# Three stages in one block, and layer-norm rows turned by transposing DMAs

## The chip, the cores and the metric

The kernel runs on all 8 cores of one Trainium2 chip. Each core takes one half (2048 rows) of one of the four sequences and writes its own rows of the output; the cores exchange nothing. The metric is the device time of the slowest core, in microseconds (us). The profile shows the slowest core of one execution, core 5.

On a core, TensorE (PE) multiplies, VectorE (DVE), ScalarE (ACT) and GpSimd (POOL) work elementwise, and SyncE (SP) issues nearly all DMAs, in program order. Every engine works through its own list of instructions and waits on semaphores.

## The reference

```python
x = L0_attn_x                                   # (4, 4096, 4096)
# attention, 8 heads of 64
qk = x @ Wqk_w.T + Wqk_b ; v = x @ Wv_w.T + Wv_b
attn = softmax(q k^T) / sqrt(512)
x2 = layernorm(x + (attn v) @ Wo_w.T + Wo_b)
# base layer and 8 low-rank experts, the 2 best of a softmax router
base = x2 @ W_base.T + b_base                   # 4096 x 4096
h = (x2 @ A_stack) * combine                    # rank 16 per expert
out = layernorm(x2 + base + 2 * h @ B_stack)
```

## The kernel before

Matmuls are bf16, sums are fp32. Four pieces follow one another, each in a block of its own that ends with all engines meeting; constants are loaded in a first block.

**Projections** (`stage_qkv`, L74). Twelve steps of 512 tokens, each of eight groups `n` of four 128-row slices of x. SP loads x (1 MiB), POOL casts it into `xbf`, PE multiplies, ACT and DVE move the results into `kT`, `qT` and `V`. The last step makes only V.

**Attention** (`stage_attn`, L261). 32 units (8 heads by 4 groups of 512 queries) of 16 steps. Per step PE does two score matmuls by keys (`by_keys`), two score matmuls by queries (`use`), of which DVE takes row maxima (L493), and two for the product with V. The maxima are wanted one unit ahead, so PE first issues 21 scores by queries with nothing beside them. Meanwhile SP and POOL bring in Wo and turn the base weights into bf16 chunks in DRAM (`load_wf`, `store_wb`), nine loads per unit.

**The middle** (`stage_of`, L548, first half). For each of 16 tiles `t` of 128 rows and 8 column blocks `c`: PE forms four matmuls of Wo (`piece`) and a fifth that adds the bias `bo` through a two-row operand (`ones2`); DVE adds the residual `xt` (L865) and takes statistics (L869); ACT normalises into `xn` (L979). PE transposes `xn` (`turn`), ACT copies it from PSUM to `x2t` (L961), PE multiplies `x2t` with the router and the A matrices (`ranks`), DVE forms the gates (`gate_a`, `gate_b`). POOL adds the base bias to the rows (`xr`, L738). SP loads three tiles ahead (`load_xo`) and stores both `xr` (to `x2r_d`) and `x2t` (to `x2T_d`).

**The base layer** (same block, second half; called F below). 20 steps `s`, each one 512-column block of the base weights over the tiles then active (`active[s]`, up to eight, one PSUM bank each). `FIRST` sets in which step a pair of tiles starts; each stays eight steps. In a step PE begins every tile with 4 slices of 128 (`begin` waits until DVE has emptied that tile's bank), goes on over 24 slices for all tiles, and ends each tile with 4 slices and the low-rank product (`ranked`): five matmuls. DVE then does two instructions per tile:

```python
dve.tensor_tensor(r, pf[t][:], r, ALU.add).then_inc(f_r, 1)                       # L939
dve.bn_stats(fst6[:, 48 * t + 6 * c:48 * t + 6 * c + 6], r).then_inc(f_st, 1)     # L941
```

After a tile's eighth step DVE and ACT normalise one half each and ACT stores it. SP loads the weight chunks (512 KB, ring of 8) and, when tiles end, the next tiles' `x2T` and rows.

Of the kernel before, what the change touches and what calls it, by code (L numbers as in the profile page):

```python
# [31 lines left out]
def chunks(t, c):  # L32
    return t.ap().rearrange("p (c n) -> p c n", c=c)
# [7 lines left out]

# [20 lines left out]
def load_consts(nc, K):  # L64
    s_const = nc.alloc_semaphore("s_const")
    with nc.Block() as blk:
        @blk.sync
        def _(sp):
            for n, (dst, src) in enumerate(K["const_loads"]):
                sp.dma_start(dst[:], src.ap()).then_inc(s_const, 16)  # L70
            sp.wait_ge(s_const, 16 * len(K["const_loads"]))


def stage_qkv(nc, K):  # L74

    kT, V, qT = K["kT"], K["V"], K["qT"]
    x_r = dram_chunks(K["x_in"])  # L80
    w_r = [dram_chunks(K[n]) for n in ("wkT", "wqT", "wvT")]
    xbf = [K["OT"][:, i * T:i * T + T] for i in range(4)]
# [14 lines left out]
    d_b = nc.alloc_semaphore("p_db")  # L97
    d_bo = nc.alloc_semaphore("p_dbo")
    s_bo = nc.alloc_semaphore("p_bo")
    with ExitStack() as st:  # L100
        sb = lambda n, sh, dt: st.enter_context(nc.sbuf_tensor(n, sh, dt))
        w1 = sb("w1_bf", [128, 32 * 512], BF16)
        w2 = sb("w2_bf", [128, 32 * 512], BF16)
        xstg = [sb("xstg%d" % i, [128, 2048], F32) for i in range(3)]
        wstg = [sb("wstg%d" % i, [128, 512], F32) for i in range(2)]
        vstg = [V[:, i * 4096:i * 4096 + 4096].bitcast(F32) for i in range(6)]
        bvb = sb("bvb", [128, 512], F32)
        bof = wstg[0][0:32, 0:128]
        bo2 = [wstg[1][0:32, i * 64:i * 64 + 64].bitcast(BF16) for i in range(2)]
        bank = [st.enter_context(nc.psum_tensor("pp%d" % i, [128, 512], F32)) for i in range(8)]  # L110
        with nc.Block() as blk:
            @blk.sync
            def _(sp):
                def load_w(w):

                    wait_pos(sp, s_wc, w - 5)
                    g = w // 2
                    sp.dma_start(vstg[w % 6].rearrange("p (c n) -> p c n", c=4), w_r[w % 2][:, 4 * g:4 * g + 4, :]
                                 ).then_inc(d_w.sem(w), 16)

# [140 lines left out]
def stage_attn(nc, K):  # L261
# [28 lines left out]
    def ring_turn(u):  # L290
        return 33 * u - 4 if u else 0
# [260 lines left out]

# [580 lines left out]
```

## Time and profile before

| | us |
|---|---|
| median of 3 runs (lowest, highest) | 2634.89 (2587.35, 2817.92) |
| the profiled execution's own time | 2595.55 |
| its span, core 5 | 2594.0 |
| spans of all cores | 2576.3 to 2594.0 |

| engine | busy us | share |
|---|---|---|
| PE | 2412.5 | 93% |
| DVE | 1098.9 | 42% |
| ACT | 841.5 | 32% |
| POOL | 575.2 | 22% |

Busy time of PE is an upper bound on its work, since matmuls overlap: a 128x512 matmul shows some 380 ns, while many in a row start one every 216 ns. The stages lie at about 0 to 600 us (projections), 600 to 1326 (attention), 1326 to 1643 (middle) and 1643 to 2594 (F). The chain of waits that ended last, where it lists the longest shares, names PE first and then the DMA from `x2t` to `x2T_d`.

### The profile page before, as it was taken

The page shows a single profiled execution, that of the slowest core. Times are in us where ns is not written, and L with a number is a line of the kernel's source. Part 1 is how long each engine was busy: PE and PEld are TensorE (multiplying, and loading weights), DVE is VectorE, ACT ScalarE, POOL GpSimd, SP SyncE. Part 2 cuts the span into 40 slices and gives each one's busy share as a digit, 9 for nine tenths or more (in the row PEclk, how much of TensorE's full clock was granted, in tenths as well). Part 3 has the DMA queues.
Part 4 walks back from the last instruction along what each step waited for, and adds up shares of the span by engine and source line. Part 5 has one row for each costly group of instructions (what it writes and reads, how often), then busy time and mean ns, then how long its engine had stood idle before and what let it go on. Part 6 is the DMA issues. An engine that isn't in the chain of part 4 may idle for free. (4 is left out here: it accounts for less than half of the span.)

```text
span 2594.0 us, 36216 instructions; the slowest of 8 cores (2576.3 to 2594.0 us)
## 1 busy us (share of the span) xinstructions
PE 2412.5 (93%) x11664; PEld 1104.2 (43%) x11664; DVE 1098.9 (42%) x1413; ACT 841.5 (32%) x1443; POOL 575.2 (22%) x504
## 2 busy tenths in 40 slices
PE   5999999997999999999978787989999889999996
PEld 2344444442444444444424444434444334444442
DVE  1101200006999999999947675211111312111123
ACT  0000100001888888888855554000000100000012
POOL 1232243435223333333325455000000000000000
PEclk9999999997999999999988898999999999999998
DMA  8945777654355555555577779952222878222247
GB/s 271 285 148 189 243 217 222 198 180 107 107 167 168 173 168 170 171 171 167 175 217 266 259 260 290 299 165 73 73 74 73 267 239 288 73 73 74 74 154 268
DMA packets 176808, 470.62 MB, mean 181 GB/s; under 512 B 15698, under 2 KB 24050, under 8 KB 163442
## 3 DMA queue, kind: packets, MB, share of 16 engines
q1 hardware_dynamic: 170868, 426.36, 53.3%
q10 hardware_dynamic: 5760, 41.95, 4.3%
q8 instruction: 103, 1.69, 0.3%
q14 instruction: 77, 0.63, 0.1%
HBM read 359.17 MB, written 100.68 MB: 177 GB/s over the span
## 5 line engine op out<-in xcount | busy, mean ns | idle before, releaser
L493 DVE TENSOR_REDUCE racc<-sS 128x1 f32<-128x1024 f32 x512 | 615.4, 1223 | 45.6 <-PE sS L29 30.1
L537 ACT ACTIVATE probs<-rb 128x512 bf16<-128x512 f32 x1024 | 543.8, 597 | 74.2 <-PE rb L29 72.6
L29 PE MATMUL of<-xt,wo_bf 128*128 128x512 bf16 x2048 | 518.6, 381 | 10.5 <-DMA xt<-wbb_d 9.3
L29 PE MATMUL pp<-OT,w_bf 128*128 128x512 bf16 x1536 | 358.3, 386 | 37.5 <-DVE w_bf L212 37.5
L29 PE MATMUL rb<-qe,kTa 128*128 128x512 bf16 x1024 | 320.1, 380 | 14.4 <-ACT probs L537 10.9
L29 PE MATMUL sS<-kTa,qm 128*128 128x512 bf16 x1024 | 311.4, 387 | 13.6 <-DVE racc L493 6.5
L29 PE MATMUL of<-xt,xr 128*128 128x512 bf16 x1024 | 294.7, 382 | 17.6 <-DMA xt<-wbb_d 16.5
L29 PEld LDWEIGHTS of<-xt,wo_bf 128*128 128x128 bf16 x2048 | 200.8, 98 | 255.1 <-issue 18.7
L29 PE MATMUL a<-probs,V 128*128 128x512 bf16 x1024 | 299.0, 379 | 0.2 <-ACT probs L537 0.2
L29 PE MATMUL of<-xt,x2t 128*128 128x512 bf16 x1024 | 291.7, 383 | 3.3 <-DVE xn L939 2.3
L1014 ACT ACTIVATE small<-small,epsc 128x1 f32<-128x1 f32 x16 | 4.7, 295 | 892.8 <-DVE small L946 881.7
L152 POOL CAST OT<-xstg 128x2048 bf16<-128x2048 f32 x96 | 182.0, 1896 | 398.7 <-PE pp L29 272.3
L939 DVE TENSOR_TENSOR bBb<-of,bBb 128x512 bf16<-128x512 f32 x32 | 21.7, 677 | 560.9 <-PE of L29 560.9
L398 POOL CAST wb<-wf 128x512 bf16<-128x512 f32 x256 | 156.7, 613 | 415.8 <-DMA wf<-wbT 412.3
L29 PEld LDWEIGHTS pp<-OT,w_bf 128*128 128x128 bf16 x1536 | 151.9, 99 | 226.6 <-issue 52.3
L29 PE MATMUL pp<-w_bf,OT 128*128 128x512 bf16 x1024 | 238.0, 379 | 0.0
L29 PEld LDWEIGHTS rb<-qe,kTa 128*128 128x128 bf16 x1024 | 100.0, 98 | 168.1 <-issue 68.4
L256 ACT ACTIVATE wo_bf<-pp,bk_sb 128x512 bf16<-128x512 f32 x32 | 21.6, 687 | 436.7 <-PE pp L29 436.7
L738 POOL TENSOR_TENSOR xr<-xn,bBb 128x1024 bf16<-128x1024 bf16 x64 | 134.8, 2140 | 126.6 <-DMA x2r_d<-xr 115.7
L29 PEld LDWEIGHTS of<-xt,xr 128*128 128x128 bf16 x1024 | 100.3, 98 | 141.2 <-issue 23.0
L29 PE MATMUL of<-wo_bf,OT 128*128 128x512 bf16 x512 | 149.4, 419 | 9.4 <-DVE xt L865 4.2
L29 PEld LDWEIGHTS of<-xt,x2t 128*128 128x128 bf16 x1024 | 100.8, 99 | 128.6 <-issue 12.0
(91 smaller groups left out, 1525.9 us busy)
## 6 DMA issues: line engine op xcount, KB each, us to landing
xstg<-xrot SPq DMA_DIRECT2D x96, 1024.0 KB, 6.8
xt<-wbb_d SPq DMA_DIRECT2D x160, 512.0 KB, 3.8
wf<-wbT SPq DMA_DIRECT2D x256, 256.0 KB, 3.2
wbb_d<-wb SPq DMA_DIRECT2D x128, 256.0 KB, 3.4
xt<-xrow SPq DMA_DIRECT2D x16, 2048.0 KB, 11.0
x2r_d<-xr SPq DMA_DIRECT2D x16, 1024.0 KB, 14.2
x2T_d<-x2t SPq DMA_DIRECT2D x16, 1024.0 KB, 15.5
out<-xt ACTq DMA_DIRECT2D x16, 1024.0 KB, 9.2
```

The lines of the kernel that those rows point to most:

```text
L29: return pe.matmul(o, l, r, start=st, stop=sp, skip_group_check=True)
L152: pool.tensor_copy(xbf[n % 4], xstg[n % 3][:]).then_inc(s_xc, 1)
L256: act.activation(dst, bank[o][:], AF.Identity, bias=b[:, m:m + 1]).then_inc(s_eva, 1)
L398: pool.tensor_copy(wb[m % 2][:, (n % 2) * 512:(n % 2) * 512 + 512], wf[n % 2][:]).then_inc(s_wc, 1)
L493: dve.reduce_max(a[:, c:c + 1], S[i % 2][:], AX.X, negate=True).then_inc(s_sr, 1)
L537: act.activation(probs[s % 6][:, k * 512:k * 512 + 512], R[r % NE][:], AF.Exp).then_inc(s_exp, 1)
L738: pool.tensor_tensor(xr[t % 2][:, cols], xn[t % 3][:, cols], bBb[:, cols], ALU.add).then_inc(s_xr, 1)
L939: dve.tensor_tensor(r, pf[t][:], r, ALU.add).then_inc(f_r, 1)
L1014: act.activation(v[:, 0:1], m[:, 1:2], AF.Ln, bias=epsc[:]).then_inc(f_ln, 1)
```

## The change

1. **One block.** All on-chip data lie in one array `arena`, all PSUM in `acc`, at fixed offsets; each stage returns one function per engine, and these are called one after the other in a single block. Where stages shared a barrier there are now semaphore waits. Constants are loaded behind the first x and weights.
2. **Early starts.** 18 of the 21 leading scores stand between the last eight groups of the projections (`tensor_early`), with their loads and fills. During the last units of attention SP issues two residual tiles, the output bias `boB` as 128 equal rows, and the A matrices (`prefetch`).
3. **Bias.** `bo` is added by POOL to the loaded residual in fp32 (`bias`), no longer by a matmul. The base bias is no longer added to the stored rows; in F, DVE adds it to PSUM, one more instruction per tile and step.
4. **Transposes.** `x2t` comes from `xn` by a transposing DMA inside SBUF; `x2T_d` is gone, and the tiles' transposed forms for F are read from the stored rows by transposing DMAs. Three tiles (13 to 15) stay in SBUF and are neither stored nor loaded again.
5. **F's plan.** Tiles start singly (`FIRST` per tile, order `TILE`), the weight ring has 6 chunks instead of 8.

```diff
+        with nc.Block() as blk:
+            @blk.sync
+            def _(sp):
+                q_sync(sp, a_sync_early)
+                a_sync(sp)
+                o_sync(sp)
...
+    def tensor_early(pe, g):
+        if g >= 2:
+            for i in range(3 * (g - 2), 3 * (g - 2) + 3):
+                score(pe, i)
...
-    FIRST = [0, 0, 2, 3, 9, 10, 11, 12]
-    NR = 8
+TILE = [0, 1, 2, 15, 14, 13, 3, 4, 5, 6, 7, 8, 9, 10, 11, 12]
+KEPT = (3, 4, 5)
+FIRST = [0, 0, 0, 1, 1, 2, 3, 3, 9, 9, 9, 10, 10, 11, 12, 12]
+NR = 6
...
+    def prefetch(sp, u):
+        if u == 27:
+            sp.wait_ge(K["a_rb"], ring(16 * 26 - 1, 1) + 1)
+            load_xo(sp, 0)
+        if u == 29:
+            sp.wait_ge(K["a_rb"], ring(16 * 28 - 1, 1) + 1)
+            load_xo(sp, 1)
+        if u == 31:
...
+            sp.dma_start(boB, K["c_boB"].ap()).then_inc(d_bo, 16)
+            sp.wait_ge(K["a_rb"], ring(16 * 30 - 1, 1) + 1)
+            for n in range(4):
+                wait_pos(sp, s_arc, n)
+                sp.dma_start(chunks(arst, 8), ar_r[:, 8 * n:8 * n + 8, :]).then_inc(d_ar, 16)
...
+        def load_x(q, f):
+            sp.dma_start_transpose(chunks(x2T[q % 8][:, f * 2048:f * 2048 + 2048], 16),
+                                   x2r_d.ap()[TILE[q], :, f * 2048:f * 2048 + 2048]
+                                   ).then_inc(d_x[2 * (q % 8) + f], 16)
...
+        def turn(t):
+            wait_pos(sp, s_ar, t - 2)
+            sp.dma_start_transpose(chunks(x2t[t % 3], 32), xn[t % 3]).then_inc(d_xt.sem(t), 16)
+        for t in range(NT - 3):
+            sp.wait_ge(s_xn, t + 1)
...
+            turn(t)
+            load_xo(sp, t + 3)
+            sp.dma_start(x2r_d.ap()[t, :, :], xn[t % 3]).then_inc(d_xr.sem(t), 16)
...
+    def gpsimd(pool):
+        for n in range(4):
+            pool.wait_ge(d_ar, 16 * n + 16)
+            pool.tensor_copy(ar_bf[:, n * 1088:n * 1088 + 1088], arst).then_inc(s_arc, 1)
+        for t in range(2):
+            bias(pool, t)
...
-                    mm(pe, po[n % 3][:], K["ones2"][:], bo2[:, c * 512:c * 512 + 512],
-                       False, True).then_inc(s_po, 1)
...
+                dve.tensor_tensor(pf[j], pf[j], bBc[s % 2], ALU.add).then_inc(f_b, 1)
...
+                dve.wait_ge(f_b, n + 1)
+                dve.tensor_tensor(r, pf[j], r, ALU.add).then_inc(f_r, 1)
+                dve.wait_ge(f_r, n + 1)
+                dve.bn_stats(fst6[:, 48 * j + 6 * c:48 * j + 6 * c + 6], r).then_inc(f_st, 1)
```

Two places where the order of instructions changes are spoken of below. The first is SP at the end of the middle. Before, each tile has a load of the residual (L652, three tiles ahead), the store of its rows (L705) and the store of its transposed form (L707); weights (L657) and half tiles for F (L662) follow:

```order
L652 DMA xt<-xrow 128x4096
L705 DMA x2r_d<-xr 128x4096
L707 DMA x2T_d<-x2t 128x4096
L705 DMA x2r_d<-xr 128x4096
L707 DMA x2T_d<-x2t 128x4096
L657 DMA xt<-wbb_d 128x2048 x4
L705 DMA x2r_d<-xr 128x4096
L707 DMA x2T_d<-x2t 128x4096
L657 DMA xt<-wbb_d 128x2048 x4
L662 DMA wo_bf<-x2T_d 128x2048 x6
```

Now each tile has its transposing DMA (L699) ahead of the load (L649) and the store (L708); the six transposes of half tiles from DRAM (L678) stand ahead of the last tile's own transpose:

```order
L649 DMA arena<-xrow 128x4096
L708 DMA x2r_d<-arena 128x4096
L699 DMA_TRANSPOSE arena<-arena 128x32x128
L673 DMA arena<-wbb_d 128x2048 x4
L699 DMA_TRANSPOSE arena<-arena 128x32x128
L683 DMA arena<-x2r_d 128x4096 x2
L678 DMA_TRANSPOSE arena<-x2r_d 128x16x128 x6
L699 DMA_TRANSPOSE arena<-arena 128x32x128
```

A tile still has three transfers, one of them of another kind. The second place is DVE in F; here its last step, with two tiles that end. Before, a sum and statistics for each tile:

```order
L939 TENSOR_TENSOR xn<-of,xn 128x512
L941 BN_STATS small<-xn 128x6
L946 BN_AGGR small<-small 128x2
L939 TENSOR_TENSOR OT<-of,OT 128x512
L941 BN_STATS small<-OT 128x6
L946 BN_AGGR small<-small 128x2
```

Now two sums and statistics, and it is the second sum (L960) that PE's next `begin` waits for:

```order
L953 TENSOR_TENSOR acc<-acc,arena 128x512
L960 TENSOR_TENSOR arena<-acc,arena 128x512
L962 BN_STATS arena<-arena 128x6
L967 BN_AGGR arena<-arena 128x2
L953 TENSOR_TENSOR acc<-acc,arena 128x512
L960 TENSOR_TENSOR arena<-acc,arena 128x512
L962 BN_STATS arena<-arena 128x6
L967 BN_AGGR arena<-arena 128x2
```

DVE's list in F is longer by one instruction for each tile and step, 128 in all.

## Rows read from the trace of the kernel before

**Rows 1.** Chain that ended last, by line: each step's share of the span.

```profile
PE of L29 33%; DMA x2T_d<-x2t 4%; DMA xt<-wbb_d 3%; DVE xt L865 1%; DMA xt<-xrow 1%; SPq L662 1%; DMA x2t<-arT 1%; ACT x2t L961 1%; DVE small L941 0%; DVE xn L939 0%; SPq L667 0%; PE of L763 0%; DVE small L869 0%; DVE bBb L939 0%; ACT xn L979 0%
```

**Rows 2.** Windows: from:to, length, busy by engine (instructions), PEclk, DMA share, GB/s.

```profile
0.00:110.00 110.00, 72.51 (x291) 30.16 (x292) 21.32 (x19) 6.35 (x9) 22.93 (x16) 0.94 0.92 283
...
640.00:1326.00 686.00, 672.89 (x3141) 301.09 (x3138) 608.42 (x613) 606.89 (x1143) 211.77 (x313) 1.00 0.53 163
...
1339.00:1595.00 256.00, 214.94 (x1543) 120.44 (x1541) 195.57 (x370) 130.22 (x145) 129.60 (x64) 0.91 0.81 264
...
1704.00:2010.00 306.00, 305.90 (x1410) 138.32 (x1411) 49.31 (x76) 0.00 (x0) 0.00 (x0) 0.99 0.26 78
2010.00:2170.00 160.00, 140.51 (x622) 61.12 (x621) 44.05 (x64) 24.72 (x40) 0.00 (x0) 0.95 0.81 259
2170.00:2530.00 360.00, 360.00 (x1668) 162.91 (x1666) 69.10 (x107) 9.82 (x18) 0.00 (x0) 1.00 0.35 109
```

**Rows 3.** SP's timeline at the start: start, length, line, DMA.

```profile
6.21 0.38 SPq L131 DMA_DIRECT2D xstg<-xrot  x1
```

**Rows 4.** Timeline of PE and DVE from projections to attention; brackets: idle before, releaser.

```profile
569.63 30.38 PE L29 MATMUL pp<-w_bf,OT 128*128 128x512 bf16 x140
606.49 1.86 PE L29 MATMUL sS<-kTa,qm 128*128 128x512 bf16 x4 [6.48 <-DMA qm<-qT]
...
633.87 1.01 PE L29 MATMUL rb<-qe,kTa 128*128 128x512 bf16 x2 [2.16 <-ACT qe L508]
...
607.61 4.85 DVE L493 TENSOR_REDUCE racc<-sS 128x1 f32<-128x1024 f32 x4 [2.12 <-PE sS L29]
```

**Rows 5.** Timeline of PE, SP and DVE from attention to the middle.

```profile
1324.75 0.59 PE L29 MATMUL a<-probs,V 128*128 128x512 bf16 x2 [0.23 <-ACT probs L537]
...
1321.04 4.19 SPq L342 DMA_DIRECT2D wbb_d<-wb  x2
...
1338.91 0.69 DVE L865 TENSOR_TENSOR xt<-of,xt 128x512 f32<-128x512 f32 x1 [5.21 <-PE of L29]
```

**Rows 6.** Waits of SP's queue: line and releaser, us in total, times, longest.

```profile
SPq L354 <- PE rb L29: 119.6, 30, 13.9
```

**Rows 7.** Groups by line and shape: busy us, mean ns of one, idle before.

```profile
L738 POOL TENSOR_TENSOR xr<-xn,bBb 128x1024 bf16<-128x1024 bf16 x64 | 134.8, 2140 | 126.6 <-DMA x2r_d<-xr 115.7 <-DMA bBb<-c_bB 11.0
...
L869 DVE BATCH_NORM_STATS2 small<-xt 128x6 f32<-128x512 f32 x128 | 88.9, 694 | 14.2 <-DVE xt L865 2.4
L865 DVE TENSOR_TENSOR xt<-of,xt 128x512 f32<-128x512 f32 x128 | 86.6, 677 | 41.7 <-PE of L29 38.2 <-DMA xt<-xrow 2.9 <-issue 0.2
```

**Rows 8.** DVE's timeline, the middle's last tile: its first sum and its closing instruction.

```profile
1579.88 0.63 DVE L865 TENSOR_TENSOR xt<-of,xt 128x512 f32<-128x512 f32 x1
...
1594.52 0.37 DVE L874 BATCH_NORM_AGGREGATE small<-small 128x2 f32<-128x48 f32 x1 [0.17 <-DVE small L869]
```

**Rows 9.** DMA issues: queue, count, KB each, median us from issue to landing.

```profile
x2T_d<-x2t SPq DMA_DIRECT2D x16, 1024.0 KB, 15.5
...
kTa<-wo_bf SPq DMA_DIRECT2D x8, 512.0 KB, 8.6
...
qm<-qT SPq DMA_DIRECT2D x32, 64.0 KB, 2.0
```

**Rows 10.** PE's timeline: F's first low-rank products and its last one.

```profile
1642.64 0.81 PE L29 MATMUL of<-OT,hsT 128*128 128x512 bf16 x3 [0.58 <-DVE hsT L904]
...
2575.54 0.38 PE L29 MATMUL of<-OT,hsT 128*128 128x512 bf16 x1
```

**Rows 11.** Timeline of DVE and PE at the end of an eight-tile step of F.

```profile
1839.59 0.69 DVE L939 TENSOR_TENSOR bBb<-of,bBb 128x512 bf16<-128x512 f32 x1 [45.78 <-PE of L29]
1840.39 0.69 DVE L941 BATCH_NORM_STATS2 small<-bBb 128x6 f32<-128x512 bf16 x1
...
1849.32 0.68 DVE L939 TENSOR_TENSOR OT<-of,OT 128x512 bf16<-128x512 f32 x1
...
1846.88 3.62 PE L29 MATMUL of<-xt,wo_bf 128*128 128x512 bf16 x16
```

More of the change, by code:

```diff
@@ new lines, in scalar @@
+    def scalar(act):
+        done = 0
+        act.wait_ge(d_c, 16 * len(K["const_loads"]))
+        for i in range(len(STEPS)):
+            kind, tok = STEPS[i]
+            for o in range(8 if kind == "KQ" else 4 if kind == "KV" else 0):
+                m = o % 4
+                if o < 7:
+                    act.wait_ge(s_po, done + o + 1)
+                else:
+                    act.wait_ge(s_mm, 8 * i + 8)
+                if o < 4:
+                    dst, b = kT[:, m * NK + tok:m * NK + tok + 512], K["bk_sb"]
+                else:
+                    dst, b = qT[:, m * T + tok:m * T + tok + 512], K["bq_sb"]
+                act.activation(dst, bank[o], AF.Identity, bias=b[:, m:m + 1]).then_inc(s_eva, 1)
+            done += 3 if kind == "V" else 7
@@ L265, in stage_attn @@
     LEAD = 4
-    NE = 3
+    EARLY = 18
     d_k = Ring(nc, "a_dk", 8)
@@ L284, in stage_attn @@
     s_ot = nc.alloc_semaphore("a_ot")
-    def ring(s, k):
-        return 2 * s + k + 1 + min(NU - 1, (s + 2) // 16)
-    def ring_turn(u):
-        return 33 * u - 4 if u else 0
     def late(kp):
@@ new lines, in score @@
+    def score(pe, i):
+        u, m = i // 16, i % 16
+        h, qc = u % 8, m // 4
+        if i == 0:
+            pe.wait_ge(K["q_eva"], 48)
+        wait_pos(pe, s_sr, i - 1)
+        if m == 0:
+            d_qm.wait(pe, u)
+            if u == 0:
+                pe.wait_ge(s_zero, 6)
+                pe.wait_ge(K["q_dc"], 16 * len(K["const_loads"]))
+            if u < 8:
+                pe.wait_ge(s_one, u + 1)
+                d_k.wait(pe, u)
+        for k in range(2):
+            col = h * NK + (m % 4) * 1024 + k * 512
+            t = mm(pe, S[i % 2][:, k * 512:k * 512 + 512], qm[u % 2][:, qc * 128:qc * 128 + 128],
+                   kTa[:, col:col + 512], True, True)
+        t.then_inc(s_sf, 1)
@@ new lines, in stage_of, with loads, load_xo @@
+    active = [[q for q in range(16) if FIRST[q] <= s < FIRST[q] + 8] for s in range(STEPS)]
+    evac = {}
+    for s in range(STEPS):
+        for q in active[s]:
+            evac[s, q] = len(evac)
+    last = {q: evac[FIRST[q] + 7, q] for q in range(16)}
+    step_end = [sum(len(a) for a in active[:s + 1]) for s in range(STEPS)]
+    def loads(q):
+        return (q < 8 and q not in KEPT) + (q >= 8) * (1 + (q - 8 not in KEPT))
+    def load_xo(sp, t):
+        wait_pos(sp, s_xn, t - 2)
+        sp.dma_start(xt[t % 3], xrow.ap()[t * 128:t * 128 + 128, :]).then_inc(d_xo.sem(t), 16)
```

1597 lines of the change are left out of this document (768 added, 829 removed).

## The prediction

> **What bounds the kernel now.** I read the chain of waits first [rows 1]. PE's own work is the largest link by far; the next is the DMA that stores the transposed tile, at home in the middle alone. The windows by stage come second [rows 2]. Attention is full: PE is busy 672.9 of 686 us at full clock. F is full too, from 1704 to 2010 and from 2170 to 2530; there 1668 matmuls start in 360 us, 0.2158 us each, the price of a 128x512 matmul below. Three places are not full. The first 110 us run at 0.92 of the DMA engines with 283 GB/s (308 GB/s if they were full). The middle (1339 to 1595) has PE at 0.91 of its clock, DVE busy 196 of 256 us and DMA at 0.81. Between 2010 and 2170 PE starts 622 matmuls, 134 us of work in 160. The boundaries between stages come last, from timelines [rows 3 to 5].
>
> So the middle and the seams can give something, and the full stages can only lose.
>
> **The change part by part.** The sum is made against the profiled execution (2595.55 us, span 2594.0). The median shown lies 39 us (1.5%) above that and the fastest run 8 below; I forecast a run like the profiled one.
>
> *Start.* The first x load was issued at 6.21 us, behind the constants and a barrier [rows 3]; it can go at about 1. The constants now follow it and delay the second group by a microsecond. The stage is DMA-bound [rows 2], so an earlier start passes through: **-4**.
>
> *Projections to attention.* The last projection matmul ends at 600.0; the first by keys starts at 633.9 [rows 4]. The 33.9 us are loads, 21 scores and their maxima, 1.21 us each (4.85 for four). Now 18 scores stand inside the last step: 36 matmuls are 7.8 us of PE. Scores have two PSUM buffers and come in threes, so the third waits for the first's maximum, some 1.0 us in each of 6 groups; the first group also waits some 3 us for the first K. After the step three scores, two maxima and the turn remain, 6 us. 33.9 - (7.8 + 6 + 3 + 6) = 11: **-11**. POOL's fills and casts queue behind one another there; what that costs PE (under a microsecond by their order) is in the 3.
>
> *Attention to the middle.* Two residual loads of 2 MiB now go into attention, 6.8 us each at 308 GB/s. SP's queue has slack: it waits 119.6 us in 30 units for PE, 4.0 a unit [rows 6], so each is absorbed within two units; if that cover were gone, the last weight loads would end up to 14 us later. The middle's first sum came at 1338.9, after a last A-V matmul at 1325.3 [rows 5]. Now DVE's first sum waits for POOL's first bias quarter, which stands behind four casts of the A matrices, which have one staging buffer: load, cast, load. SP reaches them after its last weight store, about 1322 [rows 5], with 2 MiB of bias ahead (7 us). A round is a trip of 2.0 us (the 64 KB load of rows 9), 1.8 us for 544 KB and a POOL pass of at most 2.1 us (1024 columns in [rows 7]): 5.9, four are 23. With a bias quarter of 2.1 the first sum comes at 1322 + 7 + 23 + 2 = 1354: **+15** (from +8 to +25).
>
> *The middle's body.* Before: 1338.9 to 1594.9, 256 us, 16.0 a tile [rows 5, 8]. PE loses 8 bias matmuls and 32 transposes a tile and ACT four copies; neither is the limit. DVE keeps its work: eight sums and statistics (0.677 + 0.694 us [rows 7]), gates and closing; its last tile took 15.0 us [rows 8], of which I count 1.1 as waits for PE and itself, so 13.9 is DVE's floor. POOL's four passes (4 x 2.14 us if fp32 costs what bf16 does) fit. PE is left with some 9 us a tile at 2.4 GHz; at 1.2 GHz throughout it would need 18 and bind, but a PE loaded like that is busy, and where it was busy the rows show nearly the full clock [rows 2]. The DMA queue is the other limit: a load of 2 MiB and a store of 1 MiB, 10.2 us at 308 GB/s, and a transposing DMA that no trace here shows. **Its price is the main unknown.** From below it is a plain megabyte at that rate, 3.4 us. From above it is what the store from `x2t` takes from issue to landing, 15.5 us [rows 9], queueing included. Nearest in kind are the eight copies of K inside SBUF, 512 KB each, landing after 8.6 us with about four in the queue [rows 9]: 4 us a MiB. I add half for the small pieces and take 6. The Trainium skill (DMA: Bandwidth & Descriptors, Latency and other measured facts) gives transposing DMAs an effective 261 GB/s, 4.0 us a MiB; by it the middle would be bound almost by DVE and the sum below 26 us lower, 2612 (an estimate from that page). No run here shows that rate yet. Thirteen tiles have all three transfers: 13 x 16.2 + 3 x 13.9 = 252: **-4** (at 3.4 us DVE binds and it is -34; at 15.5 us a tile takes 25.7 and it is +120).
>
> *Middle to F.* Before, from the last tile's close to the first low-rank products 47.7 us pass [rows 8, 10], of which the 96 matmuls done ahead are 20.7, so 27 are waits. Now six half-tile transposes stand ahead of the last tile's own transpose on SP: 3 MiB, then 1. At 6 us a MiB the router would wait about 24 us for them, with the same matmuls behind: 25 of waits: **-2**.
>
> *F, the new addition.* This is the part with the clearest price. At the end of an eight-tile step [rows 11] DVE starts its first sum at 1839.6, its eighth ends at 1850.0, and sums follow each other every (1849.32 - 1839.59) / 7 = 1.39 us. PE, which begins the next step at 1846.9 with four matmuls a tile, reaches the eighth tile at 1846.9 + 7 x 0.863 = 1852.9, so nobody waits; the slack is 2.9 us. A second sum that depends on the first takes 0.78 to 0.80 us more a tile (first sum to statistics, 1839.59 to 1840.39). Then the eighth bank comes free at 1839.6 + 7 x 2.17 + 0.78 + 0.68 = 1856.2, and PE waits 3.3 us. Eight of the 19 step ends are like this: 26 us. At the others fewer tiles are active or some end; with n tiles, e ending and c going on, the last bank comes 2.74 + 2.17 (n - 1) + 0.65 e after the tail's first matmul and PE wants it after 1.08 n + 0.86 (c - 1). That gives 7.8 us twice (8 tiles, 3 ending), 6.1 once, 5.6 twice, 4.3 once and 2.6 to 3.6 five times: 53 us. Together 79, and by the same working some 8 us before.
>
> *F, its other waits.* From 1642.6 to 2575.75 F takes 933 us for 4128 matmuls, 891 us of work [rows 10]: 42 us of waits, 8 of them of the kind above and 34 for DMAs, most between 2010 and 2170 [rows 2], where four tiles end at once. Now tiles end by threes and twos over longer steps, and waits at step ends give loads time, so I take 10 us; bounds are 0 and the 34 of before, since the ring is shorter and half-tile transposes stand ahead of chunks. F changes by 79 + 10 - 42: **+47**. The end gains two sums of 0.78: **+2**.
>
> Sum: -4 - 11 + 15 - 4 - 2 + 47 + 2 = +43, so 2595.6 + 43 = **2638.6**, call it 2638, 1.7% above.
>
> **The rivals.**
>
> *The transposing DMA rules the middle.* It may hold the queue it stands in, ahead of the residual load, longer than 6 us. From 7 us on (16.2 becomes 17.2 a tile) the sum passes 2650, over 2%; at 10 us it is 2690, at 15.5 us 2762. For it: DMA is at 0.81 already. Against: nothing in rows 9 is slow without a queue. 30%.
>
> *It works block by block.* If each of the 32 blocks of 128 columns pays a trip like the smallest load's 2.0 us [rows 9], a tile takes 64 us and the middle 13 x 74.2 + 42 = 1007, giving some 3390 us. The Trainium skill (VectorE: DVE Perf Modes, The three transpose paths) has 1309 ns for one 128x128 block against 390 ns on TensorE, a rule against this change; 32 in a row would be 42 us and, as an estimate from that page, some 3100. Rows 9 speak for overlap, since eight copies in one queue do not pay eight trips. 5%.
>
> *F's loads collide.* Output stores, row loads and half-tile transposes meet between steps 7 and 11; with the 34 us of before kept the sum is 2662, with as many again 2696. 7%.
>
> *DVE's second sum is hidden.* If PE's waits at step ends did not appear (because loads already hold PE there, or the scheduled banks come free sooner), the sum is 2638 - 79 = 2559, and with the cheapest transposes 2529, which is 2.6% faster. Against it stands the slack of 2.9 us against 5.5 us of added work. 8%.
>
> **How the numbers follow.** My forecast, with transposes of 3.4 to 7 us, has 50% and its own range is 2605 to 2650. Differences of 2% (52 us) are about what a measurement of this kernel can tell from no change. Faster by over 2%: most of the last rival, 0.06. Slower by over 2% (above 2647): the first three, 30 + 5 + 7, and the forecast's last microseconds, 0.43. Within: the rest, 0.51. The range reaches from 2585 (transposes of 3.4 us give 2608, F's loads without waits 2598, the rest is the seams' lower bound) to 2740 (transposes of 14 us); it leaves out the block-by-block case, part of the hidden sum and the first rival's end.
>
> **What would show it.** Transposing DMAs landing within some 6 us, and the first sums of tiles 14 to 16 us apart, show the middle right. In F, PE idle times of about 3.3 us at every eight-tile step end, released by L960, show the addition; none there would prove me wrong by 79 us. DVE's first sum of the middle some 29 us after the last A-V matmul shows the seam. If the middle's tiles stand over 17 us apart with DVE waiting for the residual or PE for the transposed tile, the first rival holds.

## The result and the profile after

The changed kernel takes 1.0495 times the kernel before (95% interval 1.0465 to 1.0526): slower. Its median is 2718.62 us of 4 runs (2716.45 to 2926.84), beside 2613.43 (2587.35 to 2817.92) for the kernel before on the same chip, of which there are 4 runs now. Ratios here leave disturbed runs out, so they can stand apart from medians; 0.01 is about 26 us. The time lies in the range (2585 to 2740), but 80 us above the forecast of 2638, and the move is 4.9% where 1.7%, within what counts as no change, was the likeliest case.

The page of the profile after, span and the chain by line [rows 1]. All of SBUF is now one tile, `arena`, and PSUM is `acc`, so lines tell more than names: L37 is every matmul, L678 the half-tile transposes of F, L699 the middle's transposes, L953 the new sum, L960 the old one.

```profile
span 2715.0 us, 35016 instructions; the slowest of 8 cores (2673.4 to 2715.0 us)
...
PE acc L37 66%; SPq L678 6%; DVE arena L960 3%; DVE acc L953 3%; DMA arena<-wbT 2%; DMA arena<-wbb_d 1%; SPq L699 1%; DVE arena L880 1%; SPq L101 1%; DMA arena<-arT 1%; POOL arena L756 1%; DMA arena<-xrow 1%; DMA arena<-xrot 1%; ACT arena L542 1%; DMA arena<-wqT 1%
```

In the chain of before a DMA that stored the transposed tile was the largest link behind PE. Now it is SP's queue in L678, 6% of the span, and DVE's two sums follow with 3% each. The windows (from:to, length, busy by engine with instructions, PEclk, DMA share, GB/s) answer to [rows 2]: the middle, then three parts of F.

```profile
1352.00:1575.00 223.00, 165.93 (x927) 82.14 (x928) 187.25 (x360) 75.15 (x87) 148.10 (x65) 0.85 0.98 275
...
1740.00:1990.00 250.00, 238.72 (x1066) 104.66 (x1065) 63.91 (x96) 0.00 (x0) 0.00 (x0) 0.97 0.24 74
1990.00:2310.00 320.00, 247.53 (x1063) 105.58 (x1062) 77.12 (x112) 24.71 (x40) 0.00 (x0) 0.89 0.77 175
2310.00:2560.00 250.00, 240.06 (x1079) 105.50 (x1078) 63.90 (x96) 0.00 (x0) 0.00 (x0) 0.97 0.24 72
```

Before, the quiet parts of F had PE busy throughout at clock 0.99 to 1.00, and the stretch in which tiles end moved 259 GB/s. Now the quiet parts have 0.96 busy at 0.97, and the stretch 1990 to 2310 does 1063 matmuls in 320 us, at 0.77 of the DMA engines with only 175 GB/s.

Stage by stage, from the same marks in both traces (span 2594.0 and 2715.0, a difference of 121.0):

| stage and its marks | forecast | measured |
|---|---|---|
| start to the first matmul by keys (633.87, now 623.97) | -15 | -9.9 |
| from there to the last A-V matmul (691.5, now 693.7 long) | 0 | +2.2 |
| to DVE's first sum (13.6, now 35.1) | +15 | +21.5 |
| to the last tile's close (256.0, now 227.8) | -4 | -28.2 |
| to F's first low-rank products (47.7, now 55.5) | -2 | +7.7 |
| F, to its last matmul (933.3, now 1060.0) | +47 | +126.7 |
| end (18.1, now 18.9) | +2 | +0.9 |
| sum | +43 | +121 |

F alone is missed by 80 us here. This core has the longest F of the eight: from the same marks they take 1022.3 to 1060.0 us (median 1029.4), before 921.8 to 936.1 (median 931.9). The kernel's time is that of its slowest core, so the long one counts. PE's waits in F on it (releaser, us in total, times, longest), and below them the largest one of before:

```profile
PE acc L37 <- DVE arena L960: 63.4, 62, 3.0
PE acc L37 <- DMA arena<-wbb_d: 57.1, 5, 25.0
PE acc L37 <- DVE arena L919: 0.6, 1, 0.6
```

```profile
PE of L29 <- DMA xt<-wbb_d: 25.9, 5, 10.3
```

That is 121 us of waits, against 32 before (25.9 for weights and 5.5 at step ends). The other 939 us of F hold 4128 matmuls, which at 0.2158 us [rows 2] are 891: 48 us went into matmuls that ran slower, where it was 10 before. The waits at step ends are about the same on every core, 62 to 66 us. Those for weight chunks are not: 57.1 us here, 30.9 to 48.7 on the other seven. Where the matmuls run slower is seen at the end of an eight-tile step, which answers to [rows 11]. First PE (start, length, count; brackets: idle before, releaser), then DVE, then three windows:

```profile
1799.13 56.19 PE L37 MATMUL acc<-arena 128*128 128x512 bf16 x256 [0.67 <-DVE arena L960]
1856.16 1.02 PE L37 MATMUL acc<-arena 128*128 128x512 bf16 x4 [0.84 <-DVE arena L960]
1858.35 1.49 PE L37 MATMUL acc<-arena 128*128 128x512 bf16 x4 [1.17 <-DVE arena L960]
1860.54 9.80 PE L37 MATMUL acc<-arena 128*128 128x512 bf16 x41 [0.70 <-DVE arena L960]
```

```profile
1856.73 0.68 DVE L953 TENSOR_TENSOR acc<-acc,arena 128x512 f32<-128x512 f32 x1
1857.51 0.69 DVE L960 TENSOR_TENSOR arena<-acc,arena 128x512 bf16<-128x512 f32 x1
1858.31 0.69 DVE L962 BATCH_NORM_STATS2 arena<-arena 128x6 f32<-128x512 bf16 x1
1858.92 0.68 DVE L953 TENSOR_TENSOR acc<-acc,arena 128x512 f32<-128x512 f32 x1
```

```profile
1856.00:1860.00 4.00, 2.51 (x8) 0.69 (x8) 3.59 (x7) 0.00 (x0) 0.00 (x0) 0.85 0.00 0
1860.00:1864.00 4.00, 3.46 (x13) 1.44 (x14) 1.09 (x2) 0.00 (x0) 0.00 (x0) 0.73 0.17 23
1864.00:1868.00 4.00, 4.00 (x20) 1.79 (x19) 0.00 (x0) 0.00 (x0) 0.00 (x0) 1.00 0.28 113
```

A tile takes DVE 2.19 us (1856.73 to 1858.92) where it took 1.39, and PE waits three times, 0.84 + 1.17 + 0.70 = 2.7 us. Behind that the granted clock falls: 0.85 and 0.73 are means of windows that lie partly at 2.4 GHz and partly at 1.2, then it is 1.00 again. A step is 61.4 us long (1799.13 to 1860.54) where it was 264 x 0.2158 = 57.0: 2.7 of the 4.4 are waits, the rest slower matmuls.

Of the waits for weight chunks 50.5 us stand in steps 8 to 11. A piece of the chain there (start, length, what):

```profile
2053.23 17.06 SPq L678
...
2100.75 18.71 SPq L678
...
2119.51 20.23 SPq L678
...
2142.56 7.24 DMA arena<-wbb_d
2149.80 0.14 issue
2149.94 10.13 PE acc L37 x33
```

SP's queue stands in one transposing DMA of 512 KB for 17 to 20 us; the chunk behind it is issued at 2142.56, and PE, without one since 2124.94, goes on at 2149.94.

### The profile page after: what moved, and what is told of

It reads as the page before. It is cut to its first block, busy times and chain, and to the rows that moved or that the text cites. A ratio compares the mean times of both kernels' runs of the same rounds, so it can differ in the third digit from the quotient of the medians.

```text
span 2715.0 us, 35016 instructions; the slowest of 8 cores (2673.4 to 2715.0 us)
## 1 busy us (share of the span) xinstructions
PE 2394.2 (88%) x11024; PEld 1066.6 (39%) x11024; DVE 1176.0 (43%) x1536; ACT 777.1 (29%) x1377; POOL 579.3 (21%) x505
## 4 chain that ended last, share of the span: by engine, by line
PE 66%; SPq 10%; DVE 8%; DMA 7%; issue 5%; POOL 2%; ACT 1%; DVEq 0%; ACTq 0%; POOLq 0%
PE acc L37 66%; SPq L678 6%; DVE arena L960 3%; DVE acc L953 3%; DMA arena<-wbT 2%; DMA arena<-wbb_d 1%; SPq L699 1%; DVE arena L880 1%; SPq L101 1%; DMA arena<-arT 1%; POOL arena L756 1%; DMA arena<-xrow 1%; DMA arena<-xrot 1%; ACT arena L542 1%; DMA arena<-wqT 1%
## 5 line engine op out<-in xcount | busy, mean ns | idle before, releaser
L37 PE MATMUL acc<-arena 128*128 128x512 bf16 (+1 forms) x10880 | 2391.6, 381 | 301.1 <-DVE arena L960 63.4
L37 PEld LDWEIGHTS acc<-arena 128*128 128x128 bf16 x10880 | 1057.0, 100 | 1620.4 <-issue 514.7
L490 DVE TENSOR_REDUCE arena<-acc 128x1 f32<-128x1024 f32 x512 | 615.2, 1222 | 65.7 <-PE acc L37 50.7
L542 ACT ACTIVATE arena<-acc 128x512 bf16<-128x512 f32 x1024 | 543.8, 598 | 72.2 <-PE acc L37 70.6
L953 DVE TENSOR_TENSOR acc<-acc,arena 128x512 f32<-128x512 f32 x128 | 87.5, 684 | 719.5 <-PE acc L37 719.5
L131 POOL CAST arena<-arena 128x2048 bf16<-128x2048 f32 x96 | 182.1, 1897 | 386.3 <-PE acc L37 244.5
L396 POOL CAST arena<-arena 128x512 bf16<-128x512 f32 x256 | 156.9, 613 | 423.9 <-DMA arena<-wbT 419.9
L756 POOL TENSOR_TENSOR arena<-arena 128x1024 f32<-128x1024 f32 x64 | 148.6, 2356 | 70.2 <-DMA arena<-xrow 70.0
L213 DVE TENSOR_TENSOR arena<-acc,arena 128x512 bf16<-128x512 f32 x32 | 21.8, 690 | 245.8 <-PE acc L37 245.8
L884 DVE BATCH_NORM_STATS2 arena<-arena 128x6 f32<-128x512 f32 x128 | 88.8, 694 | 14.5 <-DVE arena L880 2.9
L962 DVE BATCH_NORM_STATS2 arena<-arena 128x6 f32<-128x512 bf16 x128 | 88.8, 694 | 13.5 <-DVE arena L960 0.5
L960 DVE TENSOR_TENSOR arena<-acc,arena 128x512 bf16<-128x512 f32 x128 | 88.6, 692 | 13.4
## 6 DMA issues: line engine op xcount, KB each, us to landing
arena<-wbT SPq DMA_DIRECT2D x256, 256.0 KB, 3.4
wbb_d<-arena SPq DMA_DIRECT2D x128, 256.0 KB, 3.7
x2r_d<-arena SPq DMA_DIRECT2D x13, 1024.0 KB, 11.4
```

The costliest lines, as they stand in the source:

```text
L37: return pe.matmul(o, l, r, start=st, stop=sp, skip_group_check=True)
L131: pool.tensor_copy(xbf[n % 4], xstg[n % 3]).then_inc(s_xc, 1)
L396: pool.tensor_copy(wb[m % 2][:, (n % 2) * 512:(n % 2) * 512 + 512], wf[n % 2]).then_inc(s_wc, 1)
L490: dve.reduce_max(a[:, c:c + 1], S[i % 2], AX.X, negate=True).then_inc(s_sr, 1)
L542: act.activation(probs[s % 6][:, k * 512:k * 512 + 512], R[r % NE], AF.Exp).then_inc(s_exp, 1)
L756: pool.tensor_tensor(xt[t % 3][:, cols], xt[t % 3][:, cols], boB[:, cols], ALU.add).then_inc(s_xb, 1)
```

## The experiments

Theory A: F's loss has two prices, the second sum at the step ends and the transposing halves in steps 8 to 11. Its rivals: the new schedule of tiles makes the step ends wait anyway; the DMA engines are full there anyway. Besides ratios the results give F's own length, first low-rank products to last matmul (1060.0 us after, 933.3 before), from the profiled core, which leaves out what cores differ by at the start. That core need not be a typical one, so here are F and PE's waits for weight chunks over all eight cores of each profiled execution, as medians with the lowest and the highest core:

| run | F, profiled core | F, eight cores | waits for chunks, eight cores |
|---|---|---|---|
| before | 933.3 | 931.9 (921.8 to 936.1) | 24.1 (19.1 to 29.1) |
| after | 1060.0 | 1029.4 (1022.3 to 1060.0) | 34.8 (30.9 to 57.1) |
| e1_no_bias | 974.4 | 974.8 (954.3 to 980.5) | 63.6 (47.1 to 69.9) |
| e2_plain_halves | 995.4 | 991.0 (987.7 to 997.7) | 1.5 (0 to 6.9) |
| e3_neither | 920.6 | 921.5 (915.2 to 923.9) | 17.9 (12.7 to 20.2) |
| e5_act_queue | 1006.3 | 1016.8 (1006.3 to 1024.5) | 5.5 (2.7 to 6.7) |
| e6_no_stores | 1015.2 | 1002.2 (991.4 to 1015.2) | 11.9 (3.1 to 20.5) |
| e7_pool_bias | 972.8 | 973.6 (960.3 to 988.5) | 62.9 (48.8 to 74.9) |
| e10_joint | 962.6 | 952.9 (939.1 to 962.6) | 12.9 (6.3 to 15.9) |
| e11_best | 944.4 | 943.9 (931.4 to 949.8) | 5.5 (2.5 to 7.2) |
| e12_quiet | 920.1 | 915.2 (913.6 to 920.1) | 11.4 (9.6 to 16.1) |

**e1_no_bias**

```diff
-                dve.tensor_tensor(pf[j], pf[j], bBc[s % 2], ALU.add).then_inc(f_b, 1)
-                dve.wait_ge(f_b, n + 1)
```

> The changed kernel with DVE's bias sum (L953) left out, so that the base bias is missing from the output; its 19 loads stay. Theory A (F's loss has two separate prices, the second sum at the step ends and the transposing half tiles in steps 8 to 11): PE's 63.4 us of waits for L960 fall to under 10, the granted clock of F outside steps 8 to 11 goes from 0.97 back to 1.00, which gives some 30 us more, and the 57.1 us of waits for weight chunks stay or grow by up to 10 because step ends no longer give loads time: 2718 - 90 = 2628 (2615 to 2645). Rival (the step ends wait because of the new schedule of tiles, not because of the sum): the waits for L960's successor stay above 40 us, and the time above 2690.

Measured: 1.0220 (1.0187 to 1.0254), 71 us less; F 974.4. PE's waits in F:

```profile
PE acc L37 <- DMA arena<-wbb_d: 63.5, 6, 34.8
PE acc L37 <- DVE arena L958: 6.5, 17, 0.8
```

L958 is the one sum that is left. The waits at step ends fall from 63.4 to 6.5 us; the granted clock from 1740 to 1990 is 1.00. So the second sum makes the step ends wait, and not the schedule. The waits for chunks grow, by 6 us on the two profiled cores and from 34.8 to 63.6 in the cores' median: part of what the step ends give back is lost again to the chunks.

**e2_plain_halves**

```diff
-            sp.dma_start_transpose(chunks(x2T[q % 8][:, f * 2048:f * 2048 + 2048], 16),
+            sp.dma_start(x2T[q % 8][:, f * 2048:f * 2048 + 2048],
```

> The changed kernel with the 26 half-tile loads of F as plain DMAs of the same bytes from the same rows, so that F's base product reads x2 unturned. Theory A: a half no longer holds SP's queue 7 to 11 us; the waits for weight chunks fall from 57.1 to under 15 us, some 12 us of slow matmuls behind them go too, and the six halves ahead of the last tile's turn take 10 us instead of 26, which brings F's start forward by some 10: 2718 - 65 = 2653 (2640 to 2670). Rival (the DMA engines are full in steps 8 to 11 with output stores, row loads and weights, whatever the form of the halves, and the ring is 6 chunks instead of 8): at least 40 us of the waits for weight chunks stay, 2700 or more.

Measured: 1.0268 (1.0216 to 1.0320), 59 us less; F 995.4. The waits for chunks are 5.3 us, those for L960 64.3. SP's timeline at the same two blocks of halves, after first, then this kernel:

```profile
2038.11 40.54 SPq L678 DMA_TRANSPOSE arena<-x2r_d  x6
...
2098.52 43.95 SPq L678 DMA_TRANSPOSE arena<-x2r_d  x4
```

```profile
2058.46 7.80 SPq L678 DMA_DIRECT2D arena<-x2r_d  x6
...
2105.93 2.50 SPq L678 DMA_DIRECT2D arena<-x2r_d  x4
```

The same bytes from the same rows, beside the same stores: that the engines are full anyway is not the cause, the form of the DMA is.

**e3_neither**, both edits.

> Both edits at once: no bias sum, halves as plain DMAs. Theory A: the two prices are paid in different steps for the most part and add up: 2718 - 90 - 65 = 2563 (2550 to 2585), below the kernel before. Rival (one hides in the other: with step ends shorter, loads have less time and PE waits for chunks instead): the joint gain is over 25 us less than the two alone, 2590 or more.

Measured: 0.9951 (0.9927 to 0.9975), 141 us less than after, where the two alone give 71 + 59 = 130; F 920.6. By time the prices add up, within the intervals. F's medians say more: without the sum F is 54.6 us shorter (1029.4 - 974.8), with plain halves 38.4 (1029.4 - 991.0), with both 107.9. Each alone gives less than its part of the whole, so the rival holds to that extent: with one price taken away, PE waits longer for the other. Where the halves are plain the sum costs 69.5 us (991.0 - 921.5), and where the sum is gone the transposing halves cost 53.3 (974.8 - 921.5). With neither, and with its new schedule, F is 10.4 us shorter than before (931.9 - 921.5).

**e4_plain_turns**

```diff
-            sp.dma_start_transpose(chunks(x2t[t % 3], 32), xn[t % 3]).then_inc(d_xt.sem(t), 16)
+            sp.dma_start(x2t[t % 3], xn[t % 3]).then_inc(d_xt.sem(t), 16)
```

> The changed kernel with the middle's 16 transposing DMAs inside SBUF as plain copies of the same bytes, so that the router reads x2 unturned. Theory A (the middle stands at DVE's pace, 13.7 to 14.2 us a tile, and the transposes lie beside it although each holds SP's queue 5 to 14 us): middle's body and seam to F change by under 6 us, 2712 (2706 to 2720). Rival (the long holds at the first five tiles and the transpose of tile 15 set the pace at both ends): 15 us or more faster, under 2703.

Measured: 1.0484 (1.0443 to 1.0524), no change. DMA issues (count, median us to landing), after's turns and then these copies:

```profile
arena<-arena SPq DMA_TRANSPOSE x16, 10.3
```

```profile
arena<-arena SPq DMA_DIRECT2D x16, 1024.0 KB, 5.4
```

They land twice as fast, and the tiles close no closer: 219.5 us from first to last close, against 216.2 after (14.4 a tile). The transposes do not set the middle's pace; DVE's own work covers them.

Next: does a half cost by the queue that it stands in, or by the engines it uses?

**e5_act_queue**

```diff
+            if q in (2, 4, 5, 7):
+                q0, q1 = {2: (8, 11), 4: (11, 13), 5: (13, 14), 7: (14, 16)}[q]
...
+                        act.dma_start_transpose(chunks(x2T[p % 8][:, f * 2048:f * 2048 + 2048], 16),
```

> The changed kernel with the 16 late half tiles (steps 7 to 11) issued as the same transposing DMAs from ACT's queue, after the output stores of the tiles whose place they take, instead of from SP's between the weight chunks. Theory A1 (a half holds the queue that it stands in, and the chunks wait behind it in SP's queue): the waits for chunks fall from 57.1 us to under 20, 2718 - 45 = 2673 (2655 to 2690). Rival A2 (the halves keep the DMA engines themselves busy, whose share was 0.95 to 1.43 at only 79 to 267 GB/s between 2100 and 2150 us, so chunks land late from any queue): over 40 us of the waits stay, 2700 or more.

Measured: 1.0339 (1.0318 to 1.0359), 40 us less; F 1006.3. ACT's queue (first two blocks) and PE's waits in F:

```profile
2074.38 41.72 ACTq L1037 DMA_TRANSPOSE arena<-x2r_d  x6
...
2127.40 38.15 ACTq L1037 DMA_TRANSPOSE arena<-x2r_d  x4
```

```profile
PE acc L37 <- DMA arena<-x2r_d: 7.0, 2, 4.1
PE acc L37 <- DMA arena<-wbb_d: 6.3, 2, 3.5
```

The halves hold ACT's queue about as long as they held SP's, but the chunks, on the same DMA engines, are no longer late. It is the queue. In part the wait moves to the halves themselves: 7.0 us on this core, 14.2 in the cores' median. So F's median falls by 12.6 us only; the gain is that of the slowest core (the longest F falls from 1060.0 to 1024.5), whose waits for chunks had been the longest. The Trainium skill (DMA: Bandwidth & Descriptors, Rules for kernel authors) says that spreading DMAs over issuing engines gives no bandwidth and saves the sequencer's issue time alone. This run agrees: the DMAs move 174 GB/s over the span, 172 after, and the issue time was worth 40 us.

**e6_no_stores**

```diff
+            w = 64 if q < 8 else 2048
-            act.dma_start(out.ap()[r:r + 128, (n % 2) * 2048:(n % 2) * 2048 + 2048], ost[n % 4]
+            act.dma_start(out.ap()[r:r + 128, (n % 2) * 2048:(n % 2) * 2048 + w], ost[n % 4][:, 0:w]
```

> The changed kernel with the output stores of the first eight tiles (steps 7 to 11) cut to 64 of 2048 columns each, so that most of these rows of the output are missing. If halves are slow because of output stores beside them, a half takes 4.4 to 5 us again, as the six ahead of F did, and the waits for chunks fall under 20 us: 2672 (2655 to 2690). If 7 to 11 us are what a half costs by itself while chunks and rows are loaded, the holds of 40.5 and 44 us stay within a quarter and the time above 2700.

Measured: 1.0322 (1.0298 to 1.0346), 45 us less; waits for chunks 17.1 us. The four blocks hold SP's queue 32.7, 30.6, 8.6 and 15.4 us instead of 40.5, 44.0, 22.2 and 45.1:

```profile
2048.43 32.72 SPq L678 DMA_TRANSPOSE arena<-x2r_d  x6
...
2215.58 15.37 SPq L678 DMA_TRANSPOSE arena<-x2r_d  x4
```

Both readings hold in part: the output stores make the holds longer, most in the later blocks, and without them the first block still takes 5.5 us a half, more than the 4.4 ahead of F.

**e7_pool_bias**

```diff
+        for s in range(STEPS):
...
+                r = r2[q % 8][:, c * 512:c * 512 + 512]
+                pool.tensor_tensor(r, r, bBc[s % 2], ALU.add).then_inc(f_b, 1)
...
-                dve.tensor_tensor(pf[j], pf[j], bBc[s % 2], ALU.add).then_inc(f_b, 1)
```

> The changed kernel with the bias added by POOL into the kept rows ahead of each step's sum (512 columns a tile, in place), instead of by DVE into PSUM at the step's end; the result keeps its meaning. Theory A (only the work between a tile's last matmul and its bank's release counts): PE's waits at the step ends fall as without the bias, 1.022 times the kernel before, some 2650 (2640 to 2665); POOL's 8 passes of about 1.1 us, from the 2140 ns for 1024 columns, lie in a step of 57. Rival (POOL's passes slow DVE's or come late at the steps in which tiles begin): half of the 71 us or more is lost again, 2685 or more.

Measured: 1.0178 (1.0161 to 1.0195), 82 us less; F 972.8. POOL's group (count, busy us, mean ns, idle before), then PE's waits for the one sum that is left and its timeline over four step ends:

```profile
L784 POOL TENSOR_TENSOR arena<-arena 128x512 bf16<-128x512 bf16 x128 | 144.0, 1159 | 867.6 <-DMA arena<-c_bB 786.8 <-DMA arena<-x2r_d 80.8
```

```profile
PE acc L37 <- DVE arena L970: 6.6, 16, 0.9
...
1739.67 250.53 PE L37 MATMUL acc<-arena 128*128 128x512 bf16 x1160
```

The same additions, 144 us of them, show no cost on POOL ahead of the step's end. PE runs 1160 matmuls in 250.53 us, 0.2160 each, with no wait that the timeline lists. Waits in F are now 62.1 for chunks, 6.6 for the sum (L970) and 0.6, together 69.3, so the matmuls take 903.5: of the 48 us of slower matmuls 35 went with the pauses at the step ends, while the waits for chunks were about as long as on after's slowest core.

**e8_seam**

```diff
-            pool.tensor_copy(ar_bf[:, n * 1088:n * 1088 + 1088], arst).then_inc(s_arc, 1)
+            act.activation(ar_bf[:, n * 1088:n * 1088 + 1088], arst, AF.Copy).then_inc(s_arc, 1)
```

> The changed kernel with the four casts of the A matrices done by ACT, which is idle there, instead of by POOL ahead of its first bias quarter. Theory A (the seam is the chain of four loads and casts that POOL has ahead of the bias): DVE's first sum comes 14 to 18 us after attention's last matmul instead of 35, 2718 - 18 = 2700 (2693 to 2707). Rival (given back: the third tile's rows are still issued behind the A matrices and are due at the same time, and the first transposes stand behind them): the first sum is earlier, but the middle ends under 6 us earlier, 2712 or more.

Measured: 1.0456 (1.0429 to 1.0484), 10 us less by the ratios, but this interval overlaps with that of after, so the gain is not clear of noise. The first sum comes 14.0 us after the last A-V matmul (35.1 after), as theory A has it, but 6.3 us are given back: first to last close is 222.5 us. ACT's timeline tells why, its last cast and the first normalisation behind it:

```profile
1361.55 1.11 ACT L1005 ACTIVATE arena<-arena 128x1088 bf16<-128x1088 f32 x1 [7.07 <-DMA arena<-arT]
1362.56 0.28 ACT L974 ACTIVATE arena<-arena,epsc 128x1 f32<-128x1 f32 x1
```

Tile 0 had closed at 1354.45 + 0.37; its normalisation waits for the casts that now stand ahead of it on ACT.

**e9_order**

```diff
+            if f == 0:
+                sp.wait_ge(s_xn, 16)
+                turn(15)
-        sp.wait_ge(s_xn, 16)
-        turn(15)
```

> The changed kernel with the last tile's turn issued after three of the six half tiles ahead of F instead of after all six. Theory A (the 10.8 us that PE waits for tile 15 are the three halves ahead of it, 4.4 us each): F starts some 12 us earlier, the last three halves land while the router's and the ahead products run, 2718 - 11 = 2707 (2700 to 2712). Rival (the wait moves to the second halves of the first three tiles): within 4 us of 2718.

Measured: 1.0456 (1.0333 to 1.0579), inconclusive. The trace shows both sides: from the start of the last close to F's first products it is 50.7 us (55.8 after), but a chunk is now late:

```profile
1602.87 10.88 PE L37 MATMUL acc<-arena 128*128 128x136 bf16 x60 [3.23 <-DMA arena<-arena]
...
1620.26 11.90 PE L37 MATMUL acc<-arena 128*128 128x512 bf16 x48 [5.98 <-DMA arena<-wbb_d]
```

**e10_joint**: the edits of e5, e7 and e8. **e11_best**: the same with e9's order and

```diff
+            if n in (10, 12, 14, 16):
+                load_x(6 + n // 2 % 2, (n - 10) // 4)
...
+    arsts = [arst, F(O_X, 8 * 136), F(O_X + 2176, 8 * 136), arst]
```

> Three of the edits together: the bias on POOL, the late half tiles on ACT's queue, the A matrices' casts on ACT. If the prices are separate the gains add up (82 + 40 + 10 of the ratios 1.0178, 1.0339 and 1.0456 against 1.0495): 2718 - 132 = 2586, 0.998 of the kernel before (0.990 to 1.005). Rival (step ends without waits leave the loads less time, as the waits for chunks showed, 57.1 to 62 us, when the bias went): 30 us of it is lost, 1.010 or more.

> As e10_joint, and three more: the last tile's turn after three of the six half tiles; the four half tiles of the next two tiles spread over eight weight chunks of step 1 instead of in one block; the A matrices in three buffers, loaded once attention has ended, with the third tile's rows ahead of the fourth part. From the waits these end (some 12 of 55 us before F, 5 to 7 us for a chunk in step 1, 6 us of ACT's casts ahead of the first normalisation): 22 us less than e10_joint, 0.990 of the kernel before (0.980 to 0.997). Rival (the waits only move): within 6 us of e10_joint.

Measured: e10 1.0017 (0.9969 to 1.0065), 124 of the 132 us; F 962.6. By time little is lost between the edits. In F part of it is: PE's waits for the late halves grow from 7.0 us in e5 to 38.8 (from 14.2 to 26.2 in the cores' median), so there the rival holds in part:

```profile
PE acc L37 <- DMA arena<-x2r_d: 38.8, 6, 11.8
```

e11 0.9956 (0.9923 to 0.9989); F 944.4. The three small edits give 16 us of the 22 expected, with intervals that overlap.

**e12_quiet**: e11, but the halves are turned in steps 2 to 6 into the idle output buffers, stored, and loaded plainly in steps 7 to 11 from SP's queue.

```diff
+            sp.dma_start_transpose(chunks(stage(j), 16), x2r_d.ap()[TILE[q], :, f * 2048:f * 2048 + 2048]
...
+            sp.dma_start(x2T_d.ap()[q - 8, :, f * 2048:f * 2048 + 2048], stage(j)).then_inc(d_ts.sem(j), 16)
...
+            if n >= 20 and n % 2 == 0:
+                j = (n - 20) // 2
...
+                if j < 16:
+                    turn_late(j)
+                if 2 <= j < 18:
+                    store_late(j - 2)
```

> As e11_best, but the 16 late half tiles are turned ahead of their time: in steps 2 to 6, where the DMA engines are a quarter to a third busy, SP issues one transposing half for every two weight chunks into the output's staging buffers, idle until step 7, and stores it; steps 7 to 11 then load turned halves with plain DMAs from SP's queue. Theory A (a transposing half costs nothing where the engines and the queue have room, and it is its place among stores, rows and chunks that cost): the 33.7 us of waits for half tiles and most of the 14 for chunks go, with the slow matmuls behind them, none come in steps 2 to 6: 25 to 35 us less than e11_best, 0.984 of the kernel before (0.977 to 0.991). Rival (stores, rows and chunks alone fill the late steps, or the holds of 4 us and more in steps 2 to 6 starve the ring of chunks): no better than e11_best, 0.993 or more.

Measured: 0.9900 (0.9876 to 0.9924), median 2563.02 us, the fastest version here and 1.0% faster than before; F 920.1. Two of the halves in SP's timeline, and the window that holds most of them:

```profile
1707.63 4.74 SPq L693 DMA_TRANSPOSE arena<-x2r_d  x1
...
1721.93 3.26 SPq L693 DMA_TRANSPOSE arena<-x2r_d  x1
```

```profile
1680.00:1880.00 200.00, 200.00 (x928) 90.69 (x927) 38.94 (x60) 0.00 (x0) 34.44 (x31) 1.00 0.59 154
```

Halves of 3.1 to 4.7 us, one for every two chunks, cost PE nothing: 928 matmuls in 200 us. F is 24.3 us shorter than in e11 and the kernel 15 (0.0056), where 25 to 35 were expected. PE's waits for DMAs in F went from 33.8 us (27.0 for halves, 6.8 for chunks) to 16.1, 12.2 of it for one chunk in step 8. That is the first of three which SP issues from 1991.05 on, behind six plain loads of turned halves:

```profile
1985.48 5.09 SPq L683 DMA_DIRECT2D arena<-x2T_d  x6
1991.05 8.95 SPq L673 DMA_DIRECT2D arena<-wbb_d  x3
```

```profile
2024.78 12.04 PE L37 MATMUL acc<-arena 128*128 128x512 bf16 x45 [12.22 <-DMA arena<-wbb_d]
```

It is issued 21 us before PE runs out of work (2012.56), and PE goes on 33.7 us after the issue, where a chunk lands after 4.4 us in the median. Whether the six halves ahead of it or the stores and rows beside it make it late was not tried.

## Why the prediction was wrong

Outside F the errors of the stages are +5, +2, +6, -24, +10 and -1 us; that they cancel to -2 is luck. F is the miss, and by the prediction's own sum it comes apart into three pieces. F was to take 891 us of matmuls, 79 of waits at step ends and 10 of other waits, 980; on the profiled core it took 891, 64, 57 and 48 for slower matmuls, 1060. The waits at step ends came out 15 us below the forecast, the other waits 47 above, and the 48 had no term.

*Start and projections, -15 against -9.9.* The mechanism is there: the third score of a group stalls 1.05 us as forecast (1.0). The first group waits 6.17 us for K where 3 were taken.

*Seam, +15 against +21.5.* The chain is the one described, and in absolute time it came out: first sum forecast at 1354, measured at 1352.78. But the sum counted 15 us as gained before it; the weights' last store but one hardly moved with that (1318.91, from 1321.04), so the gain ran into this wait. A term on a queue that the earlier gain does not move cannot be added to that gain.

*Middle, -4 against -28.2.* Mis-sized. I added the transfers of a tile, 10.2 us and 6, to 16.2 and let the queue set the pace; tiles stand 14.4 us apart, near DVE's pace (floor 13.9; the last seven are 13.7 to 13.8 apart), with the DMA engines at 0.98. What the middle gained is PE's share: DVE waited 38.2 us for PE there before [rows 7] and 8.1 now.

```profile
DVE arena L880 <- PE acc L37: 8.1, 9, 5.5
```

Whether the bias matmuls or the transposes taken off PE gave this was not tried. The transposes' own price (10.3 us to landing) is above what I took and has no effect (e4), so the first rival, at 30%, fell, and so did block by block: 16 blocks in a hold of 3.1 to 4.7 us are 0.2 to 0.3 us each. The Trainium skill (VectorE: DVE Perf Modes, The three transpose paths) has 1309 ns for one block; these DMAs of many blocks do not bear it out as a price for each. The Trainium skill (DMA: Bandwidth & Descriptors, Latency and other measured facts) has 261 GB/s, which would be 2.0 us for a half (an estimate from that page); the quiet halves of e12 hold the queue 3.1 to 4.7 us and the six ahead of F 4.4 each (26.42 together), and the measurement decides.

*Middle to F, -2 against +7.7.* The six halves held SP 26.42 us and the last turn 4.94 more, 31 where 24 were forecast for both. The 10.4 us that PE waited for those halves besides were not in the sum.

*F, the new addition, 79 against 63.4 of waits.* The mechanism, place and size of the waits are right: PE waits at step ends behind L960, 2.7 us where 3.3 were forecast at eight tiles. The sum put at nothing, and without a reason, what follows each pause: the granted clock falls, and the matmuls behind the pauses took 35 us more (e7). That is the second step that failed. The term net of before's 8 was 71; taken away it gave 71 to 82 us of time, and 55 to 70 of F's median: waits that were forecast too high and a clock that was left out cancel in part.

*F, its other waits: the first step that failed.* Forecast 10, bounds 0 and 34; measured 57.1 on the core that set the time and 34.8 in the cores' median, and slower matmuls behind them. Judged by F's medians, what was 10 - 42 + 8 = -24 became -10 without transposing halves and +28 to +43 with them. The words "half-tile transposes stand ahead of chunks" were in the prediction, but not multiplied out: at my own 6 us a MiB the six of step 8 were to hold SP 18 us, while six chunks of five tiles last PE 6 x 20 x 0.2158 = 26 us. That left 8 us of slack, which any slowing by traffic eats; with stores beside them they took 40.5. The bound, the waits of before, came from a kernel in which loads there did not hold the queue, so it bounded nothing. Nor were they 34: that was a remainder, and the trace lists 25.9 us for weights and 5.5 at step ends; some 10 of the 42 were slower matmuls. The rival "F's loads collide" (7%) named the place, and its 2696 was still 22 us short.

The chances: 0.43 on slower was close to half, yet mostly on the wrong rival. That the range held is luck: it reached to 2740 for slow transposes in the middle, which cost nothing there.

## What to carry to other kernels

Price a transposing DMA twice, once for its landing and once for the time that its queue stands; then ask what is queued behind it and how many microseconds of work that consumer has in store at that step, not on average. Put such DMAs where queue and engines have room (e12) or on a queue on which nothing urgent follows (e5), and work on an operand that is ready early ahead of the step's end on an idle engine (e7) instead of between the last matmul and the bank's release. If two queues both transpose, the Trainium skill (DMA: Bandwidth & Descriptors, Silent corruption: two transposing streams in flight at once) wants the later one to wait for the earlier one's completion; e5 does so, and no run here shows what happens otherwise.

## What the runs showed of the hardware

- A transposing DMA of 512 KB holds its issuing queue: 3.1 to 4.7 us in a quiet stretch (e12), 4.4 on average among six of its kind, 6.8 and 11 on average beside output stores and row loads, where one alone took up to 20.2 (after). Six plain ones of the same bytes held it 7.8 us together (e2).
- Between 2130 and 2140, in the longest hold of after, the DMA engines were at full share (1.43, counted by the packets that begin in the window) with 79 GB/s:

```profile
2130.00:2140.00 10.00, 0.00 (x0) 0.00 (x0) 0.86 (x1) 0.00 (x0) 0.00 (x0) 0.50 1.43 79
```

- Three pauses of PE with 2.7 us in all were followed by a granted clock of 0.73 from 1860 to 1864 (after). In e7, without a pause from 1739.67 to 1990.20, the clock of 1740 to 1990 is 1.00.
